# New orders of TensorE's work in two attentions, and sixteen slots for the second one's exponentials

**Profiler page.** How to read it: one execution, slowest core, us unless ns; L and a number is a source line. 1 busy time by engine, 2 the same in 40 slices (tenths; PEclk the granted TensorE clock), 3 DMA queues, 4 the chain that set the end, 5 groups by cost and what they waited for, 6 DMA issues and landing times.

```text
span 1901.6 us, 30821 instructions
## 1 busy us (share of the span) xinstructions
PE 1729.3 (91%) x10574; PEld 711.1 (37%) x10574; DVE 1371.3 (72%) x2373; ACT 1132.7 (60%) x2396; POOL 307.9 (16%) x407
## 2 busy tenths in 40 slices
PE   4599999998888989999789999999999999999876
PEld 2234444443444346666322222222222222222354
DVE  5577777777778536455787888888888888883386
ACT  2236666665555654333323777777777777777776
POOL 4100000001222225545610000000000000000265
PEclk9779999999999999999656999999999999999998
DMA  7644545333220102131331111111111111000000
GB/s 205 165 95 109 130 127 132 67 46 42 46 41 14 28 23 57 54 90 43 100 77 18 18 18 18 18 18 18 18 18 18 18 18 18 1 2 1 1 23 23
DMA packets 97576, 93.73 MB, mean 49 GB/s; under 512 B 47214, under 2 KB 75507, under 8 KB 95376
## 3 DMA queue, kind: packets, MB, share of 16 engines
q1 hardware_dynamic: 79872, 48.01, 15.3%
q0 software_dynamic: 9920, 37.87, 5.6%
q10 hardware_dynamic: 7632, 5.88, 1.1%
HBM read 48.03 MB, written 40.86 MB: 47 GB/s over the span
## 4 chain that ended last, share of the span: by engine, by line
PE 70%; DVE 14%; ACT 5%; issue 4%; POOL 3%; DMA 3%; ACTq 1%; POOLq 0%; DVEq 0%; SPq 0%
PE ps L855 20%; PE ps L839 17%; PE ps L806 17%; DVE rowmax L1488 8%; PE ps L1035 2%; PE ps L1015 2%; ACT probs L1228 2%; DMA k_parts<-Q 2%; PE ps L1007 2%; PE ps L871 2%; PE ps L1025 2%; ACTq L1145 1%; PE ps L809 1%; PE ps L842 1%; ACT oT L1232 1%
## 5 line engine op out<-in xcount | busy, mean ns | idle before, releaser
L1488 DVE TENSOR_REDUCE rowmax<-ps 128x1 f32<-128x1024 f32 (+7 forms) x1024 | 974.5, 987 | 249.2 <-PE ps L806 125.1
L1228 ACT ACTIVATE probs<-ps 128x512 f32<-128x512 f32 (+3 forms) x1792 | 859.6, 556 | 365.7 <-PE ps L839 225.5
L806 PE MATMUL ps<-K,Q 72*128 72x512 bf16 (+3 forms) x1792 | 541.0, 376 | 41.6 <-DVE rowmax L1488 32.3
L839 PE MATMUL ps<-Q,K 75*128 75x512 bf16 (+3 forms) x1792 | 537.3, 361 | 14.0 <-ACT probs L1228 9.8
L855 PE MATMUL ps<-probs,V 128*9 128x512 f32 (+3 forms) x3584 | 442.2, 555 | 0.0
L839 PEld LDWEIGHTS ps<-Q,K 75*128 75x128 bf16 x1792 | 166.0, 98 | 371.5 <-ACT probs L1228 269.5
L806 PEld LDWEIGHTS ps<-K,Q 72*128 72x128 bf16 x1792 | 151.4, 99 | 338.3 <-DVE rowmax L1488 182.5
L585 POOL TENSOR_SCALAR rtmp<-mv 128x4 f32<-128x4 f32 x8 | 1.9, 234 | 808.3 <-DVE mv L1407 808.3
L809 PE MATMUL ps<-causal,identb 128*128 128x128 bf16 x512 | 115.7, 228 | 0.0
L855 PEld LDWEIGHTS ps<-probs,V 128*9 128x9 f32 x3584 | 60.5, 89 | 144.4 <-ACT probs L1228 77.8
L1736 DVE TENSOR_TENSOR Q<-ps,Q 128x352 f32<-128x352 f32 x78 | 40.9, 524 | 98.5 <-ACT Q L1275 84.6
(11 more groups left out here) (227 smaller groups left out, 1421.5 us busy)
## 6 DMA issues: line engine op xcount, KB each, us to landing
dispatch<-wg POOLq DMA_DIRECT2D x16, 1170.0 KB, 9.0
Q<-q_parts SPq DMA_DIRECT2D x288, 64.0 KB
K<-k_parts SPq DMA_DIRECT2D x144, 64.0 KB
q_parts<-Q POOLq DMA_DIRECT2D x16, 384.0 KB, 3.6
Q<-dispatch SPq DMA_DIRECT2D x78, 65.0 KB, 1.8
probs<-returned SPq DMA_DIRECT2D x8, 512.0 KB, 4.0
k_parts<-Q POOLq DMA_DIRECT2D x8, 384.0 KB, 8.0
V<-v SPq DMA_DIRECT2D x16, 144.0 KB
```

The source lines that it names most:

```text
L806: last = pe.matmul(buf[:, c:e], Q[0:CROSS, slot, j, i * P:(i + 1) * P], K[0:CROSS, slot, kj, c:e], start=True, stop=not diag)
L839: last = pe.matmul(ps[:, bank, c:HALF], K[0:KROWS, q, kj, t * P:(t + 1) * P], Q[0:KROWS, q, j, h * HALF + c:(h + 1) * HALF], start=True, s ...
L1228: act.activation(probs[:, (4 * m + j) % PR, c:HALF], ps[:, B_BANKS[(4 * m + j) % 3], c:HALF], ACT.Exp, scale=SCALE).then_inc(sl["exp_done" ...
L1488: dve.tensor_reduce(rowmax[:, par, 8 * j + i:8 * j + i + 1], score_a(i % 2)[:, 0:hd.keys(i)], AX, ALU.max).then_inc(sl["max_done"], 1)
```

**Old kernel.**

| what | value |
|---|---|
| time, median of 3 runs | 1916.95 us (1916.47 to 1917.86) |
| the profiled execution's own time | 1903.78 us |
| its span | 1901.6 us |
| TensorE busy, share of the span | 1729.3 us, 91% |
| VectorE | 1371.3 us, 72% |
| ScalarE | 1132.7 us, 60% |
| chain of waits that ended last | TensorE 70%, VectorE 14%, ScalarE 5% |

**Reference program.**

```python
# layer 0, causal
scores = jnp.einsum('bshi,bthi->bsth', q, k) + mask
weights = jax.nn.softmax(scores / math.sqrt(d), axis=2)
wv = jnp.einsum('bsth,bthi->bshi', weights, v).reshape(b, s, d)
return wv @ Wo
...
# layer 1, no mask
qkt = jnp.einsum('brkqa,bkca->brkqc', q5, k) / scale
attn = jax.nn.softmax(qkt, axis=-1)
s = jnp.einsum('brkqc,bkca->brkqa', attn, v)
...
return s + s @ w_o
...
x = x + attn0(layernorm(x)); x = x + experts(layernorm(x))
x = x + attn1(layernorm(x)); x = x + ffn(layernorm(x))
```

**Change tried.** Both strings of letters are new: the same letters in another order. The exponentials of the second attention get sixteen slots: eight more lie in `wg` and `wu`, the experts' weights, which that attention no longer needs. ScalarE's wait for the product that last read a slot is moved accordingly. The first attention keeps its eight slots.

```diff
-PR = 8
+PR = (8, 16)
...
 ORDERS = [
-    "bbbbaabpaabbbabapabbbabbpbbbabapcabbbatbpnbababbabbapapaabbababbababbapbbbaabpbampsabbabbabbbappactn",
-    "bbbbababbpbabbapbbababbpbabbabpbbababbpabbapbbababbpbbbapcabbtnbpbabbabbapbabbabbapabbbabpbbbababpmsbbbabapbabbbapapactn",
+    "bbbaabbabapababbabbbappabbababbabbabapbcabbabpbabababtppbnababbabbabbappababbababbabbpbmasbbbappcatn",
+    "bbbbaabbpbabbabbbabbabpbabbabpbababbpbbaabbpbbababpbbbababpbabbabpcbababpbabbabpbababbpbabbbtpnmsbbbaabbpbabbapbbbaappactn",
 ]
...
-        probs = sb("probs", [P, PR, HALF])
+        probs = sb("probs", [P, PR[0], HALF])
...
+        def prob(l, n):
+
+            k = n % PR[l]
+            if k < PR[0]:
+                return probs[:, k, :]
+            room = (wg, wu)[(k - PR[0]) // 4]
+            return room[:, :, :].rearrange("p e f -> p (e f)")[:, (k % 4) * HALF:(k % 4 + 1) * HALF]
...
-                                         probs[:, (4 * m + j) % PR, c:HALF],
+                                         prob(l, 4 * m + j)[:, c:HALF],
...
-                                if j == 0:
-                                    act.wait_ge(sl["pv_done"], G * g + m + 1)
-                                act.activation(probs[:, (4 * m + j) % PR, c:HALF], ps[:, B_BANKS[(4 * m + j) % 3], c:HALF],
+                                if j == 0 and (l == 0 or G * g + m >= PR[1] // 4):
+                                    act.wait_ge(sl["pv_done"], G * g + m + 3 - PR[l] // 4)
+                                act.activation(prob(l, 4 * m + j)[:, c:HALF], ps[:, B_BANKS[(4 * m + j) % 3], c:HALF],
                                                ACT.Exp, scale=SCALE).then_inc(sl["exp_done"], 1)
```

More of the change, by code:

```diff
@@ L150 @@
 ORDERS = [
-    "bbbbaabpaabbbabapabbbabbpbbbabapcabbbatbpnbababbabbapapaabbababbababbapbbbaabpbampsabbabbabbbappactn",
-    "bbbbababbpbabbapbbababbpbabbabpbbababbpabbapbbababbpbbbapcabbtnbpbabbabbapbabbabbapabbbabpbbbababpmsbbbabapbabbbapapactn",
+    "bbbaabbabapababbabbbappabbababbabbabapbcabbabpbabababtppbnababbabbabbappababbababbabbpbmasbbbappcatn",
+    "bbbbaabbpbabbabbbabbabpbabbabpbababbpbbaabbpbbababpbbababpbabbabpcbababpbabbabpbababbpabbbtpnmsbbbaabbpbabbapbbbaappactn",
 ]
```

**Effect.** Change in run time: -0.46%.

The changed kernel takes 1908.03 us (median of 8 runs, 1899.9 to 1913.5) where the kernel before takes 1917.15 us (1915.43 to 1920.46). The ratio is 0.9954 with a 95% interval of 0.9938 to 0.9971: faster by about 9 us, 0.46%. The two profiled executions say it the other way round, with spans of 1901.6 us before and 1909.9 us after, because the execution profiled before was about 13 us quicker than its kernel's median and the one after 4 us slower. The first lies in one place: from the last turn of maxima in the first attention to the first one of the second it took 361.4 us (649.9 to 1011.3), where the profiled executions of the six other kernels in this document, with either order, took 376.7 to 381.9 us.

The account below looks back on a forecast made before the run. TensorE was taken to bound both attentions. Savings of 18.4 us in the first and 8.3 us in the second made 26.7 us, lowered to 21 us for routing: 1896 us forecast, range 1876 to 1916 us.

Parts of the forecast that it names:

- one product's wait: First attention: a product waiting amid its eight passes takes 1.60 us against 1.05; most such waits should go, 0.55 us a quad.
- three more joined pairs of products: First attention: going from one joined pair to four saves 0.20 us per pair, 0.60 us a quad.
- 16 x (0.55 + 0.60): First attention, all sixteen quads: removed product wait plus added joined pairs, 18.4 us in all.
- 5.7 us off the whole sum: Later first attention: routing on VectorE holds TensorE back and swallows some gain, so 26.7 us was taken as 21 us.
- 16 x (0.32 + 0.20): Second attention, all sixteen quads: removed product wait plus one joined pair, 8.3 us in all.
- the wait of one product: Second attention: a product waiting amid its passes takes 1.37 us against 1.05; most such waits should go, 0.32 us a quad.
- one joined pair: Second attention: going from no joined pair of products to one saves 0.20 us a quad.
- The rival, three transposed scores in a row: Both attentions: bank stalls and longer idle VectorE or ScalarE lose 0.5 us net a quad, 1933 us; chance of slower 0.11.

**Why the prediction was right in its direction and wrong in its size.**

**The measured gain of about 9 us is the first attention's new order in the quads without routing.** Such a quad went from 32.28 to 31.02 us; seven of them in a row took 217.1 us in place of 226.0. The new first order alone took 1910.98 us (ratio 0.9951, 0.9931 to 0.9971) and the second attention's part alone 1913.18 us (0.9979, 0.9951 to 1.0006), both beside 1918.04 us of the kernel before.

**Right: what a quad without routing gives back.** The prediction priced one product's wait at 0.55 us and three more joined pairs of products at 0.20 us each, 1.15 us a quad; 1.26 us were measured. The rows bear out both terms: the product of 1.60 us became one of 1.04 us, and a quad issues its products in eight groups in place of eleven.

**Wrong, the main step: "16 x (0.55 + 0.60)" for the first attention.** It counted all sixteen quads and took 5.7 us off the whole sum, with the routing that VectorE does in the later quads as a reason. But these quads gave nothing: seven of them, from turn to turn, took 281.0 and 279.4 us in two kernels with the new order there, and 277.0, 278.9 and 281.3 us in three with the old one. With the old order in the last eight quads alone, the kernel took 1905.66 us, no slower than the 1908.03 us of the full change. So the sum should have had seven or eight quads, 9 to 10 us, in place of sixteen.

**What holds the routed quads is VectorE; that the clock takes the new order's gain there is worked out from rows.** When VectorE's row maxima in these quads were cut to half of the keys, its work in that stretch went from 217 to 157 us, the stretch from 281.0 to 239.6 us at a granted clock of 1.00, and the new order was 11.7 us faster than the old one with the same relief (251.3 us). So the order does suit these quads. At the full clock it is ahead even under the whole load, with 38.5 us a quad against 40.2 us. But the clock was at the lower level for some 38 and 44 us of the stretch with the new order, against 10 to 14 us with the old one, and a quad with such a fall took 42.3 us at a mean clock of 0.88. An estimate from these rows: 1.7 us in each of seven quads is 12 us gained, and 24 to 34 us more at half the clock cost at most half of that, 12 to 17 us. No run of its own shows that the falls alone make up the difference, since the relief took waits and falls away together.

Why the clock stays low for longer with the new order is open. Waits for VectorE stood ahead of a fall, three of 0.54, 0.41 and 0.29 us within 4 us, and then the granted clock was 0.50 for some 10 us. But three waits as long (0.54, 0.41 and 0.34 us) stood at the same place of a quad that kept the full clock, and in the kernel before two longer ones, 0.52 and 1.14 us, were followed by a fall of only some 3.4 us. Nor is VectorE's load always there: from 660 to 680 us, in the last quad of the first attention, VectorE was busy for 0.55 us in both kernels, and the mean clock was 0.73 with the new order and 1.00 before.

The Trainium skill ("TensorE: Matmul & The Clock Gate", section "A second HAM failure mode: psum-queue depth-cycling") describes a TensorE that idles shortly but often between groups of matmuls until its clock goes to and fro between its two levels. This trace agrees in so far as short idle stretches, none over 0.54 us, stood ahead of a fall from 1.00 to 0.50; waits as long in another quad were followed by none.

The Trainium skill ("TensorE: Matmul & The Clock Gate", section "Terms") sets the penalty at the throttled time times the share of the clock that is taken away. The quad at a mean of 0.88 lost 0.12 x 42.3 = 5.1 us of clock by that estimate; the quads at the full clock were 3.8 us shorter, so the measurement is below the rule. One reason stands in the rows: at the lower level the pair of products took 3.25 us, 1.7 times its 1.90 us and not twice.

**Wrong, a smaller step: "16 x (0.32 + 0.20)" for the second attention.** It added the wait of one product, 0.32 us, and one joined pair, 0.20 us, in each quad. Both terms came true: every product now takes 1.05 us, and the two joined ones lie 1318.09 - 1316.26 = 1.83 us from start to next start, where one alone takes 0.98 us and a gap ahead of it. But the new order put the turn of the maxima right behind a normalisation of VectorE's, and TensorE waits 0.34 us for it in each quad, a term that the sum didn't have. 0.32 + 0.20 - 0.34 = 0.18 us is left, and the quad indeed went from 47.65 to 47.45 us: about 3 us in all, not 8.3.

**The rival, three transposed scores in a row stalling on the banks by 0.5 us a quad, didn't come.** The seven quads from the second to the ninth turn of maxima in the first attention and the thirteen steady ones of the second all became shorter.

**What to carry to other kernels.**

Price a new order stage by stage: a saving read in quads in which one engine is alone the limit doesn't carry over to quads in which a second engine has extra work, even when TensorE still looks 90% busy there (252 of 279 us in the kernel before). When an order takes a wait away, look at what it has moved next to the operations that wait for another engine; in the second attention the new wait of 0.34 us was as large as the old one of 0.32 us. And read the granted clock of a stretch beside its busy time: a routed quad took 38.5 us at the full clock and 42.3 us at a mean of 0.88. A difference of 4 us between one execution each is too little to rest a finding on: the old order alone gave 277.0 to 281.3 us in the routed stretch.

**What was not expected of the hardware.**

With less idle time in TensorE the routed stretch ran at a lower mean clock: TensorE was busy 259.69 of 281 us at 0.92 with the new order and 249.93 of 277 us at 0.98 with the old. A busy time that includes matmuls at half the clock isn't a gain.

Executions of one kernel differed by more than the change: eight of the changed kernel spread over 13.6 us (1899.9 to 1913.5), and a single profiled execution of the kernel before was 15 to 20 us quicker than those of the other kernels in the stretch around the experts alone. From 700 to 800 us its mean clock was 1.00, where the changed kernel's was 0.91.
